# Preparation before a tile loop: state powers by complex products on half the channels, statistics in two parts, inputs packed and loaded in another order

### What is the reference?

```python
def s4d(x, log_dt, A_re, A_im, C_re, C_im, D_skip):      # 256 channels, 64 states, L = 32
    dt = jnp.exp(log_dt); A = A_re + 1j * A_im; C = C_re + 1j * C_im
    dtA = dt[:, None] * A
    dC = C * (jnp.exp(dtA) - 1.0) / A
    powers = jnp.exp(dtA[:, :, None] * jnp.arange(L))
    K = 2.0 * jnp.einsum('dn,dnl->dl', dC, powers).real
    ...                                                  # y = causal convolution of x with K
    return y + x * D_skip
...
scores = jnp.einsum('bthd,bghd->bhtg', Q, K) / np.sqrt(DH).astype(np.float32)
topv, topi = jax.lax.top_k(scores, K_TOP)                # softmax over the 32 largest
...
x = layernorm(x_text, g_norm_in, b_norm_in)
scale_in, shift_in = jnp.split(c_t @ W_film_in + b_film_in, 2, axis=-1)
x = x * (1.0 + mod_gate * scale_in) + mod_gate * shift_in
y = s4d(x, log_dt, A_re, A_im, C_re, C_im, D_skip)
...
x = x + _L0_xattn_ref(_layernorm(x, axis=-1), ctx_768, ...)
x = x + _L0_attn_ref(_layernorm(x, axis=-1), ...)
x = x + _L0_ffn_ref(_layernorm(x, axis=-1), ...)         # 8 experts, top 2
```

### What does the change do?

1. State powers. The channels are laid out as two halves of 128 over the 64 states, so real and imaginary parts stand beside each other in the columns. One exponential, one sine and one cosine give the first power; powers 2 to 8 come by complex products on VectorE, 16 and 24 on GpSimd. The 32 lag products on TensorE become 64 with 64 rows each.
2. Statistics. Preparation takes those of tiles 0 to 3; the other twelve stand in the loop's first step, their inverse roots in the second, the rows for them in the third.
3. Inputs. Small inputs are laid out together (`head`, `cols`, `rows5`, ...), and the loads have another order: the mask, the first tokens and the first context come first, later tokens last.
4. Order of work. Scores and top 32 of tile 0 are put between pieces of the state kernel; FiLM rows go to GpSimd, half of the FiLM weights and the scaling of `w1` and `qk_w` to ScalarE; the query keys of tile 1 come last in the preparation.

```diff
-            A(logdt[:, :], logdt[:, :], ACT.Exp).then_inc(s["setup_dt"], 1)
-            for j, power in enumerate(WEXP):
-                A(ang[:, j, :], s4a[:, 1, :], ACT.Copy, scale=float(power)).then_inc(s["setup_mul"], 1)
-            A(ang[:, NPOW:NPOW + NP, :], ang[:, 0:NP, :], ACT.Identity, scale=1 / TWO_PI, bias=phase[:, 0:1])
-            A(ang[:, NPOW + NP:2 * NPOW, :], ang[:, NP:NPOW, :], ACT.Identity, scale=1 / TWO_PI, bias=phase[:, 1:2]).then_inc(s["setup_turn"], 1)
-            for j, power in enumerate(WEXP):
-                ins = A(expw[:, j, :], s4a[:, 0, :], ACT.Exp, scale=float(power))
+            A(a3[:, 2, :], a3[:, 2, :], ACT.Exp).then_inc(s["setup_dt"], 1)
+            A(ang[:, 18, 0:128], s4a[:, 0, :], ACT.Exp).then_inc(s["setup_exp"], 1)
+            A(ang[:, 19, 0:128], ang[:, 17, 0:128], ACT.Sin, bias=half_pi[:, :])
+            A(ang[:, 19, 128:256], ang[:, 17, 128:256], ACT.Sin).then_inc(s["setup_sin"], 1)
...
+            act.wait_ge(s["film_mm"], 1)
+            A(film1[:, 2 * D:4 * D], B1[:, :], ACT.Copy, scale=mgate)
+            A(film2[0:64, 2 * D:4 * D], D1[0:64, :], ACT.Copy, scale=mgate[0:64, :]).then_inc(s["film_a"], 1)
...
+                ins = A(w1[:, k, :], w1[:, k, :], ACT.Copy, scale=gffn[:, k:k + 1])
...
             act.wait_ge(s["kf_mm"], 1)
             copy(kern_f[:, :], D1[0:NF, 0:D], "kf_sb")
+            keyed(Tile(1))
             run(step)
```

VectorE, where the loop's `run(step)` comes after all of these:

```diff
-            for t in range(NT):
...
-                link(V.scalar_tensor_tensor(ang[:, 0:NPOW, :], turn, -PI_HI, ang[:, 0:NPOW, :], ALU.mult, ALU.add))
-                link(V.scalar_tensor_tensor(ang[:, 0:NPOW, :], turn, -PI_LO, ang[:, 0:NPOW, :], ALU.mult, ALU.add))
...
-                link(V.tensor_tensor(expw[:, :, :], expw[:, :, :], ang[:, 0:NPOW, :], ALU.mult))
...
+            def powers(x, y, to, n, temp):
+                yy = expw[:, y:y + n, :].rearrange("p m (u b) -> p (m u) b", u=2)
+                o1, o2 = ang[:, temp:temp + n, :], ang[:, temp + n:temp + 2 * n, :]
+                V.tensor_tensor(o1.rearrange("p m (u b) -> p (m u) b", u=2), yy, wide(expw[:, x, 0:128], 2 * n), ALU.mult)
+                link(V.tensor_tensor(o2.rearrange("p m (u b) -> p (m u) b", u=2), yy, wide(expw[:, x, 128:256], 2 * n), ALU.mult))
+                zz = expw[:, to:to + n, :]
+                V.tensor_tensor(half(zz, 0), half(o1, 0), half(o2, 1), ALU.subtract)
+                return V.tensor_tensor(half(zz, 1), half(o1, 1), half(o2, 0), ALU.add)
...
+            tokens(0, N_FIRST)
...
+            link(powers(1, 1, 2, 1, 8))
+            link(powers(2, 1, 3, 2, 8))
+            powers(4, 1, 5, 4, 8).then_inc(s["w8_v"], 1)
+            root_rows(0, 0, N_FIRST)
+            maxima(first, 0)
+            take(first, 0)
...
+            products(0)
+            top8(first, 0, 1)
+            find8(first, 0, 2)
+            maxima(first, 1)
+            take(first, 1)
+            dve.wait_ge(s["pw_g"], 1)
...
+            products(1)
+            products(2)
...
+            dve.wait_ge(s["film_mm"], 1)
...
+            top8(first, 1, 1)
+            top8(first, 1, 2)
             run(step)
```

TensorE, in its new order, and the loop's own additions:

```diff
+            query(first)
+            keyed(first)
+            rows_of_roots(0, 0, N_FIRST)
+            for k in range(BT):
+                scores(first, k)
+            pe.wait_ge(s["ld_film"], LD_FILM)
...
             for lag in range(T):
...
-                ins = MM(PA[rows, 0:D], hot[:, T - 1 - lag:2 * T - 1 - lag], ang[:, lag, :], start=lag < 4, stop=lag >= T - 4 and lag % 4 > 0)
+                for h, bank in enumerate((PA, C0)):
+                    ns = slice(NS * h, NS * h + NS)
+                    ins = MM(bank[rows, 0:D], hot[ns, T - 1 - lag:2 * T - 1 - lag], ang[ns, lag, :], start=0 < lag < 4, stop=lag >= T - 4)
...
+            keyed(Tile(1))
             run(step)
...
+                if a and a.n == 1:
+                    tokens(4, 8)
...
+                if a and a.n == 2:
+                    wait(pool, s["bnx_done"], 4)
+                    roots(N_FIRST, NT)
```

SyncE:

```diff
+            load(a3[:, :, :], d["a3"], "ld_a")
+            load(vm8[:, :], d["vmask"], "ld_vm")
+            load(head[:, :], d["head"], "ld_head")
+            sp.dma_start(xT[0][:, :, :], d["xT"][0]).then_inc(ld_xT[0], 16)
+            tokens(0)
+            contexts(Tile(0))
+            load(c2[:, :, :], d["c2"], "ld_c")
             sp.wait_ge(s["setup_v"], 1)
             load(mask_dram.rearrange("a (b g) -> (a b) g", b=BT), vm[:, :], "scratch_out")
...
             sp.wait_ge(s["scratch_out"], 32)
+            rest(Tile(0))
             load(anyb[:, :], any_dram.rearrange("b o -> o b").broadcast_to([128, NB]), "ld_any")
+            load(wff[:, :, 0:2 * D], d["W_film_in"], "ld_film")
+            load(wff[:, :, 2 * D:4 * D], d["W_film_out"], "ld_film")
...
+            for k in range(1, 4):
+                tokens(k)
```

More of the change, by code:

```diff
@@ L90, in build @@
         x_all = sb("x_all", [128, NT, D])
[L91 to L95, removed]
+        head = sb("head", [128, 128 + T + 2 * 128 + DV])
+        ident = head[:, 0:128]
+        sel = head[:, 128:160]
+        wq = head[:, 160:416].rearrange("p (a b) -> p a b", a=2)
+        wk = head[:, 416:608]
+        cols = sb("cols", [128, 128 + 2 * NF + 2 * T - 1 + 21])
+        block_mask = cols[:, 0:128].rearrange("p (a b) -> p a b", a=BT)
+        dft_x = cols[:, 128:224]
+        dft_k = cols[:, 224:320]
+        hot = cols[:, 320:383]
+        b1raw = cols[:, 383:391]
+        gffn = cols[:, 391:393]
+        bffn = cols[:, 393:395]
+        e_b1 = cols[:, 395:403]
+        mgate = cols[:, 403:404]
+        rows5 = sb("rows5", [128, 5, D])
+        gin, bin_, gout, bout, b2 = (rows5[:, k, :] for k in range(5))
+        rep = sb("rep", [128, BT, 128])
         film1 = sb("film1", [128, 4 * D])
@@ L316, in _ @@
[L316 to L326, removed]
@@ L349, in step @@
                     wait(sp, s["z_v"], a.count(1, -1))
[L350 to L356, removed]
+                    contexts(a)
+                    rest(a)
                 if dd:
@@ L373, in _ @@
+            load(dft_y[:, :], d["dft_y"], "ld_w")
+            load(wvo[:, :, :], d["wvo"], "ld_w")
+            load(route[:, :, 0:NE], d["routeT"], "ld_w")
+            sp.wait_ge(s["fills"], N_FILLS)
+            load(e_b2[0:NE, :], d["e_b2"], "ld_w")
+            for k in range(1, 4):
+                tokens(k)
             sp.wait_ge(s["qkw_mm"], 1)
@@ new lines, in _, with pairs @@
+            filled(pT_blk[:, :, :], 1.0 / D)
+            filled(half_pi[:, :], HALF_PI)
+            filled(mhalf[:, :], -0.5)
+            filled(expw[:, 0, 0:128], 1.0)
+            filled(expw[:, 0, 128:256], 0.0)
+            filled(gateT[:, :], 0.0)
+            filled(e_b2[:, :], 0.0)
+            pool.wait_ge(s["fills"], N_FILLS - 2)
+            filled(qk2[64:65, :, :, :], 1.0)
+            filled(zT2[64:65, :], 1.0)
+            pool.wait_ge(s["fills"], N_FILLS)
+            def pairs(v):
+                return v.rearrange("p (o b) -> p o b", o=1).broadcast_to([128, 2, 128])
@@ new lines, in squared @@
+            def squared(x, y, to, last):
+                o1, o2 = ang[:, 24, :].rearrange("p (a b) -> p a b", a=2), ang[:, 25, :].rearrange("p (a b) -> p a b", a=2)
+                xr, xi = (expw[:, x, 128 * k:128 * k + 128] for k in range(2))
+                yy, zz = (expw[:, k, :].rearrange("p (a b) -> p a b", a=2) for k in (y, to))
+                tt(o1, yy, pairs(xr), ALU.mult)
+                link(tt(o2, yy, pairs(xi), ALU.mult))
+                tt(zz[:, 0, :], o1[:, 0, :], o2[:, 1, :], ALU.subtract)
+                ins = tt(zz[:, 1, :], o1[:, 1, :], o2[:, 0, :], ALU.add)
+                if last:
+                    ins.then_inc(s["pw_g"], 1)
+                else:
+                    link(ins)
@@ new lines, in _, with roots @@
+            are, aim = a3[:, 0, :], a3[:, 1, :]
+            pool.wait_ge(s["ld_a"], 16)
+            link(tt(a_abs[:, :, :], a3[:, 0:2, :], a3[:, 0:2, :], ALU.mult))
+            tt(a_abs[:, 0, :], a_abs[:, 0, :], a_abs[:, 1, :], ALU.add).then_inc(s["a_sq"], 1)
+            def roots(first, last):
+                n = last - first
+                v, y = var_x[:, :, first:last], rs_x[:, :, first:last]
+                h, t, m = (b[:, 0:2 * n].rearrange("p (a b) -> p a b", a=2) for b in (nw_h, nw_t, mhalf))
+                link(ts(v[:, 0, :], mean_x[:, first:last, 1], EPS, None, ALU.add))
+                link(ts(v[:, 1, :], mean_x[:, first:last, 1], 1.0 + EPS, EPS * EPS, ALU.mult, ALU.add))
+                ts(h, v, -0.5, None, ALU.mult)
+                link(tt(y, v, m, ALU.pow))
+                link(tt(t, y, y, ALU.mult))
+                link(tt(t, t, h, ALU.mult))
+                link(ts(t, t, 1.5, None, ALU.add))
+                tt(y, y, t, ALU.mult).then_inc(s["rsx_done"], 1)
@@ new lines, in _ @@
+            pool.wait_ge(s["bnx_done"], 1)
+            roots(0, N_FIRST)
```

(170 more changed lines are left out.)

526 lines of the change are left out of this document (208 added, 318 removed).

### Where does the old version spend its time?

One profiled execution on the slowest core, in us unless ns is written; L12 is line 12 of the kernel. 1 busy time (PEld: TensorE's weight loads), 2 busy tenths in 40 slices (PEclk: granted clock), 3 DMA queues, 4 the chain that ended last, 5 costly groups with the idle time before them and its releaser, 6 DMA issues.

```text
span 648.1 us, 12648 instructions
## 1 busy us (share of the span) xinstructions
PE 563.0 (87%) x4314; PEld 420.1 (65%) x4314; DVE 519.7 (80%) x1772; ACT 304.0 (47%) x777; POOL 270.8 (42%) x629
## 2 busy tenths in 40 slices
PE   0148379778999999999999999999999999989967
PEld 0134234647787878787878787868687878776746
DVE  5599983686898989898989898989898989885443
ACT  5324001333646464646464646464646464635432
POOL 2742420235354545453535353535353636252421
PEclk9998565797999999999999999999999999999998
DMA  5196133030303030303030303030303030000000
GB/s 191 52 284 174 65 139 112 2 112 2 105 8 115 10 113 10 112 14 110 16 106 18 105 18 105 18 105 18 105 18 105 18 105 10 2 9 2 9 1 16
DMA packets 21127, 42.70 MB, mean 66 GB/s; under 512 B 5221, under 2 KB 13878, under 8 KB 20552
## 3 DMA queue, kind: packets, MB, share of 16 engines
q1 hardware_dynamic: 21064, 41.91, 20.6%
HBM read 39.73 MB, written 2.16 MB: 65 GB/s over the span
## 4 chain that ended last, share of the span: by engine, by line
PE 71%; DVE 4%; issue 3%; ACT 2%; POOL 2%; POOLq 0%; DVEq 0%
PE BB L1052 9%; PE D L1052 9%; PE BB L1075 8%; PE D L1069 7%; PE SS L1044 4%; PE SS L1045 4%; PE PC L1171 2%; PE PC L1206 2%; PE PC L1173 2%; PE BB L1129 2%; PE BB L1130 2%; PE BB L1166 2%; PE BB L1165 2%; PE SS L1027 2%; PE PC L1114 2%
## 5 line engine op out<-in xcount | busy, mean ns | idle before, releaser
L475 POOL TENSOR_SCALAR var_in<-mv 128x1 f32<-128x1 f32 x64 | 14.1, 220 | 249.9 <-DVE mv L780 143.8
L819 DVE MATCH_REPLACE8 work<-top,work 128x257 f32<-128x257 f32 x192 | 77.2, 409 | 0.0
L1052 PE MATMUL D<-ang,e_w 128*128 128x128 f32 x512 | 72.1, 288 | 0.0
L813 DVE MAX8 top<-work 128x8 f32<-128x257 f32 x192 | 70.9, 411 | 0.0
L1052 PEld LDWEIGHTS D<-ang,e_w 128*128 128x128 f32 x512 | 64.1, 198 | 10.1 <-issue 10.1
L1069 PE MATMUL D<-expw,ang 128*128 128x256 f32 x256 | 64.7, 383 | 1.2 <-ACT ang L549 0.9
L1052 PE MATMUL BB<-ang,w 128*128 128x128 f32 x512 | 64.6, 287 | 0.9 <-ACT ang L544 0.9
L1052 PEld LDWEIGHTS BB<-ang,w 128*128 128x128 f32 x512 | 61.5, 200 | 4.1 <-issue 2.7
L1075 PE MATMUL BB<-expw,ang 128*128 128x256 f32 x256 | 57.9, 379 | 0.0
L574 ACT ACTIVATE expo<-SS,nmax,srs 128x257 f32<-128x257 f32 x64 | 32.7, 562 | 46.4 <-DVE work L799 46.2
L1044 PE MATMUL SS<-ctx_t,qk 128*128 128x257 f32 x128 | 44.0, 428 | 10.8 <-DMA ctx_l<-in_ctx_l 5.0
(11 more groups left out here) (254 smaller groups left out, 1273.1 us busy)
## 6 DMA issues: line engine op xcount, KB each, us to landing
ctx_n<-in_ctx_n SPq DMA_DIRECT2D x16, 768.0 KB
ctx_t<-in_ctxT SPq DMA_DIRECT2D x16, 514.0 KB
ctx_t<-in_ctxT SPq DMA_DIRECT2D x16, 257.0 KB
x_all<-in_x SPq DMA_DIRECT2D x4, 512.0 KB, 5.4
xT<-in_xT SPq DMA_DIRECT2D x16, 128.0 KB, 2.3
out<-out_sb SPq DMA_DIRECT2D x16, 128.0 KB, 1.7
ctx_l<-in_ctx_l SPq DMA_DIRECT2D x64, 24.0 KB
w<-in_W SPq DMA_DIRECT2D x1, 1024.0 KB
```

What stands on the lines that cost most here:

```text
L813: V.max(top[:, 2 * q + k, 8 * r8:8 * r8 + 8], work[:, 2 * q + k, :]).then_inc(chains["top"], 1)
L819: V.match_replace(work[:, 2 * q + k, :], top[:, 2 * q + k, 8 * r8:8 * r8 + 8], work[:, 2 * q + k, :], TAKEN).then_inc(chains["taken"], 1)
L1052: ins = MM(bank[:, 128 * m:128 * m + 128], w[:, k, at:at + 128], xs[:, 128 * k:128 * k + 128], start=k == 0, stop=k == 1)
```

### How fast was the old version?

| what | before |
|---|---|
| median of three runs | 654.56 us |
| the profiled execution, its time beside its span | 650.08 us, 648.1 us |
| PE / PEld / DVE / ACT / POOL busy, of the span | 87 / 65 / 80 / 47 / 42% |
| DVE busy in 30 to 90 us, from the stretches of 10 us | 8.75, 8.30, 9.79, 9.79, 9.82, 9.75 us |
| PE busy in the same stretches | 2.90, 7.29, 9.04, 7.34, 1.94, 6.04 us |
| granted TensorE clock in the same stretches | 1.00, 1.00, 1.00, 0.73, 0.50, 0.67 |
| loads in the same stretches | 237, 339, 238, 107, 0, 210 GB/s |
| chain that ended last, by engine | PE 71%, DVE 4%, issue 3%, ACT 2%, POOL 2% |

### What was expected?

VectorE's queue was taken to bound the preparation, so the loop would start 23 us sooner, near 67 us, and pay 3 us back: 654.6 - 23 + 3 = 634.6 us. Predicted 634 us, range 625 to 644.

### What happened to the run time?

Faster: a run takes 3.2% less time than it did.

The kernel after takes 633.39 us (median of four runs, 630.13 to 635.15), the kernel before beside it 654.52 us: the ratio is 0.9675, interval 0.965 to 0.970. So it is 21.1 us faster.

What follows compares the result with a forecast made beforehand.

Steps and rivals of the forecast that it cites:

- VectorE's queue bounds the preparation: Before the tile loop: VectorE's queue, nearly full from 31.6 to 89.27 us, sets when the loop starts.
- the way to a slower kernel: Loads queue behind the mask's trip, preparation stays as long, loop pays 6.4 and 4.3 us: 665 us; chance slower 0.04.
- The last link of the kernel before: End of preparation: TensorE's first loop scores at 90.90 us follow VectorE's first loop instruction at 89.27 us.
- VectorE has about 21 us less to do, and waits less: VectorE before the loop: narrower passes, fewer statistics and work moved to other engines save about 21 us; waits shrink too.
- the three wide products: VectorE in the preparation: 11.01 us while GpSimd used the same operands, expected to stay near 8 us.
- The waits: Preparation: waits shrink too, as GpSimd's power, 5.75 us on 32 columns, works on 8; no separate size given.
- Four microseconds come back on TensorE and behind it: End of preparation: doubled lag products, tile 1's query keys after the kernel transform, and film weights landing first cost 4 us.
- Twice as many lag products: TensorE in the preparation: doubled lag products count against the gain, the last eight lags being 2.89 us before.
- Statistics of twelve tiles fewer save 6.4 us: VectorE in the preparation: statistics of four tiles instead of sixteen take 2.1 of 8.5 us, saving 6.4 us.
- The loop pays 3 us: Loop: statistics of 12 tiles (6.4 us) and GpSimd powers (4.3 us) mostly fall into idle time; 3 us charged.
- The 4.20 us power of GpSimd: Loop on GpSimd: powers moved there take 4.3 us, mostly in idle time while the pipeline fills.

### Why was the prediction right?

It said 634 us and 633.39 us were measured: the preparation ends about 20 us sooner, and the loop pays nearly nothing for it. The main cause is the loop's earlier start: its first scores begin at 70.37 us, for 90.90 in the kernel before, 20.5 us of the 21.1 us gained. But several terms of the sum were mis-sized and cancelled, and that the median comes within 0.6 us of the forecast is luck: the four runs of after lie between 630 and 635 us, and the two profiled executions differ by 14.7 us.

- *VectorE's queue bounds the preparation.* Right for the kernel after, up to its last 15 us: with four passes of 4.45 us put back on VectorE the loop started 17.9 us later for 17.8 us of work. Only half the story for the kernel before: with its wide passes cut to one table the loop started 4.7 us sooner, not 15, because the first scores of tile 0 still waited for their context until 40.0 us. Loading and handling the mask first as well brought those scores to 33.7 us and the loop's start to 79.8 us. The gain needs both the shorter work and the earlier loads; the kernel after has its first scores at 20.4 us. The prediction named the loads only as the way to a slower kernel, and gave them no term in its sum.

- *The last link of the kernel before.* The prediction has TensorE's first scores follow VectorE. TensorE's program waits there for one thing more, the experts' second weights, which are loaded into the table of powers once the wide products have read it. That load went out at 83.88 us and took 6.8 us to land, so until 90.68 us; VectorE was through at 89.36 us, and the scores came at 90.90. With the passes cut, and with the mask first as well, the same load landed at 85.95 and 79.58 us, 0.2 us ahead of the loop's start at 86.18 and 79.78. So the load came last, by these times, and cost at most about 1.5 us. The kernel after waits for it only inside the loop. No run took this wait away alone. From the list of loads and SyncE's timeline of before:
```profile
expw<-in_e_w SPq DMA_DIRECT2D x1, 1024.0 KB, 6.8
```
```profile
83.88 0.41 SPq L306 DMA_DIRECT2D expw<-in_e_w  x1
```

- *VectorE has about 21 us less to do, and waits less.* The work was right in sum: up to the loop's first row at 89.27 us VectorE was busy for 70.9 us in the kernel before, and up to the end of its large work at 57.85 us for 48.8 us in the kernel after, 22.1 us less. One term in it was wrong: the three wide products were to fall from 11 to 8 us and took 11.1, since GpSimd's product of the same size still runs beside them; so the other work fell by more than was counted. The waits were too small: VectorE stood idle for 18.4 us before and 9.0 after, 9.4 us less, where the prediction's 23 us leave about 6 for all waits. So VectorE's part ended 31.4 us sooner.

- *Four microseconds come back on TensorE and behind it.* Too small, and for the wrong reason. Twice as many lag products cost nothing: two groups of 16 lags took 1.96 us at a granted clock of 1.00 and 3.21 us at 0.59, where groups of 8, 8 and 16 lags of the kernel before took 1.94 and 1.93 us at 0.50 and 2.89 us at 0.66, so about 1.9 us for 16 lags at the full clock in either kernel. (The 2.89 us are those of the last sixteen lags, not of the last eight, as the prediction reads them.) What cost was the order behind them: VectorE was done at 57.85 us and the loop's scores came at 70.37 us, a tail of 12.5 us, where TensorE of before followed VectorE by 1.6 us. In that tail stand the products of W1 with b_ffn (6.99 us), the scaling of w1 on ScalarE (2.19 us) and behind that, though the state kernel's lags were complete at 50 us, its transform and the keys of tile 1. With seven of the eight columns of those products left out the loop started 5.9 us sooner. Part of the tail is the clock: the same products took 3.89 us in the kernel before, at a granted clock of 0.93 for 0.50, so 3.1 of the 6.99 us. So 31.4 us gained and 10.9 us lost make 20.5 us; the prediction had 21 and about 6 gained and 4 lost. No run moved these products into the 5 us before them in which TensorE was idle, or the transform ahead of them, so what the order alone is worth was not measured.

- *Statistics of twelve tiles fewer save 6.4 us.* Right: with all sixteen back in the preparation the loop started 6.5 us later, and the time was 641.43 us.

- *The loop pays 3 us.* It paid less. From its first scores to the third tile's wide products took 95.7 us before and 95.1 us after. The first step was 0.8 us longer with the statistics in it, and the following ones took that back. The 4.20 us power of GpSimd in the second step held up nothing that can be seen there.

- *What the prediction did not see.* The spans of the two profiled executions lie only 14.7 us apart, since eleven steady steps were 32.17 us long in the one and 32.55 us in the other, 4.2 us in all. With GpSimd's addition of b2 held back until VectorE had scaled the probabilities, all steady steps took 32.17 us and the time fell to 628.12 us. The 0.38 us are therefore a collision of two instructions and no cost of the new preparation: up to that scaling the step takes the same time in both traces to 0.01 us. The runs of after at 630 and 635 us may differ by the same collision, which fits in size, but only one execution was traced; those of before lie between 648 and 657 us, more than it can explain. Another 2.3 us lie behind the last wide products, where the query and value products of the attention took 2.08 and 1.75 us at a granted clock of 0.83 (600 to 610 us), for 1.16 and 1.03 us at 1.00 (610 to 630 us) in the kernel before.

The Trainium skill, SBUF — State Buffer, section "Who interferes with whom", says that VectorE and GpSimd share a pair of ports, that a tensor_scalar on VectorE can take it, and that whoever issues first holds it for the whole instruction while the other is blocked. The trace agrees in the durations: the scaling took 0.82 us, to the end of GpSimd's addition, or 0.24 us. Which of the two was issued first the traces do not show: by their records the scaling begins 0.06 us ahead in either case. The same section says that a VectorE instruction with two inputs in the buffer contends with GpSimd's reads; here too the trace agrees, with a product of 2.29 us undisturbed and one of 6.62 us that began after GpSimd's.

### What carries over to other kernels?

Where an engine's queue looks full, ask what its next piece would have waited for: cutting 15 us of passes gave 4.7 us until the loads came sooner too. When the longest queue of a preparation shrinks, follow the chain behind it; here a tail of 12.5 us took its place, and one group of products in it, cut by 6 us, was worth 5.9. In a loop whose steps repeat, two instructions that begin within a tenth of a microsecond on engines that disturb each other can cost the same in every step, here 0.38 us in eleven steps; holding one back by a semaphore cost nothing that the run shows.

### What did the runs show of the hardware?

- A 0.24 us scaling of 32 columns on VectorE takes 0.82 us, to the end of GpSimd's 0.72 us addition, in some steps and not in others, though their starts lie 0.06 us apart in either case.
- A product of 2048 columns on VectorE takes 2.29 us when it begins ahead of GpSimd's product of the same size and 6.62 us when it begins behind it; GpSimd's takes 6.63 us.
- A scaling of 256 elements on one partition took GpSimd 2.42 us when it began 0.21 us after the first of those VectorE products, and the next like it 0.93 us.
- GpSimd's power takes 5.75 us for 32 columns, 4.20 us for 24 and 1.92 us for 8.
- Sixteen lags as 64 instructions on 64 rows took 3.21 us at a granted clock of 0.59, as 32 instructions on 128 rows 2.89 us at 0.66: halving the rows doubled the count of instructions and not the time.
- Thirty-two instructions of one column each on TensorE took 3.89 us at a granted clock of 0.93 and 6.99 us at 0.50.
